# Mixture-of-experts stages: each row computed by its two experts alone, in blocks of 128 rows placed by expert

**Profile.** How to read it: one execution, slowest core, us unless ns; L and a number is a source line. 1 busy time by engine, 2 the same in 40 slices (tenths; PEclk the granted TensorE clock), 3 DMA queues, 4 the chain that set the end, 5 groups by cost and what they waited for, 6 DMA issues and landing times. The chain is left out here.

```text
span 2395.6 us, 39270 instructions
## 1 busy us (share of the span) xinstructions
PE 2098.3 (88%) x13282; PEld 1217.3 (51%) x13282; DVE 1504.1 (63%) x4621; ACT 1388.9 (58%) x2655; POOL 464.5 (19%) x687
## 2 busy tenths in 40 slices
PE   2599999996998999999934399999999799999997
PEld 1234333332776767676722143333333477777775
DVE  5688888891248778877886578888876122333331
ACT  2277778774555666665622167777757455555552
POOL 1032323222003211221122122223222100000000
PEclk9599999996999999999976569999969799999998
DMA  2313031202000000000000212121200200000001
GB/s 76 49 22 52 14 51 16 40 1 71 1 1 1 1 1 1 2 1 1 1 0 0 41 31 38 26 41 24 41 14 2 71 1 1 1 0 0 0 0 36
DMA packets 35847, 46.05 MB, mean 19 GB/s; under 512 B 7330, under 2 KB 26324, under 8 KB 35668
## 3 DMA queue, kind: packets, MB, share of 16 engines
q1 hardware_dynamic: 34448, 43.09, 9.6%
q10 hardware_dynamic: 1220, 0.68, 0.1%
HBM read 12.29 MB, written 2.10 MB: 6 GB/s over the span
## 5 line engine op out<-in xcount | busy, mean ns | idle before, releaser
L495 ACT ACTIVATE f_pt<-ps 128x512 f32<-128x512 f32 (+3 forms) x1536 | 658.9, 501 | 304.3 <-PE ps L448 295.6
L538 DVE CUSTOM_DVE_ANT_0 f_junk<-ps,sb_mask 128x256 bf16<-128x256 f32 (+3 forms) x1024 | 451.1, 486 | 121.8 <-PE ps L419 118.4
L933 ACT ACTIVATE f_experts_h<-ps,sb_fcols 128x512 f32<-128x512 f32 x512 | 334.5, 687 | 274.1 <-PE ps L831 270.5
L917 PE MATMUL ps<-f_w,f_experts_h 128*128 128x128 f32 x4096 | 490.0, 279 | 0.0
L917 PEld LDWEIGHTS ps<-f_w,f_experts_h 128*128 128x128 f32 x4096 | 479.9, 195 | 17.5 <-issue 13.2
L448 PE MATMUL ps<-f_qt,f_ka 32*128 32x512 f32 (+3 forms) x1536 | 453.4, 458 | 32.9 <-ACT f_pt L495 30.8
L831 PE MATMUL ps<-sb_ft,f_w 128*128 (+1 forms) x1024 | 467.3, 601 | 4.3 <-issue 2.2
L419 PE MATMUL ps<-f_ka,f_qs 32*128 32x512 f32 (+3 forms) x1536 | 354.7, 470 | 70.6 <-DMA f_ka<-f_raw 39.9
L1158 DVE SCALAR_TENSOR_TENSOR f_experts_acc<-ps,f_experts_shares,f_experts_acc 128x128 f32<-128x128 f32 x512 | 144.0, 344 | 382.7 <-PE ps L917 382.7
L462 PE MATMUL ps<-f_pt,f_va 128*9 128x512 f32 (+3 forms) x3072 | 350.2, 531 | 0.1
L544 DVE TENSOR_REDUCE f_partial<-ps 128x2 f32<-128x1024 f32 x256 | 309.5, 1219 | 31.0 <-PE ps L419 29.1
(11 more groups left out here) (136 smaller groups left out, 1805.2 us busy)
## 6 DMA issues: line engine op xcount, KB each, us to landing
f_qs<-f_hi SPq DMA_DIRECT2D x256, 32.0 KB
f_ka<-f_hi SPq DMA_DIRECT2D x256, 32.0 KB
f_w<-in_L_ffn_w SPq DMA_DIRECT2D x32, 256.0 KB, 5.4
f_xt<-sb_ft SPq DMA_DIRECT2D x8, 512.0 KB, 2.9
f_qs<-f_raw SPq DMA_DIRECT2D x128, 32.0 KB
f_ka<-f_raw SPq DMA_DIRECT2D x128, 32.0 KB
sb_x<-in_L_attn_q_x SPq DMA_DIRECT2D x4, 512.0 KB, 7.5
out_dram<-sb_x SPq DMA_DIRECT2D x1, 2048.0 KB, 8.7
```

The lines of the kernel that those rows point to most:

```text
L495: nc.scalar.activation(pt[:, slot(n, it.x), head_of(it, a), 0:width], bank(bank_at(it, a), width), ACT.Exp, scale=SCALE).then_inc(bank_don ...
L538: last = nc.vector.tensor_tensor_reduce(junk[:, it.du % 2, a, 0:width], ps[:, at + a * BANK:at + a * BANK + width], mask[:, BANK - width:B ...
L917: last = nc.tensor.matmul(ps[:, col:col + P], h1[:, (k - 1) % 2, c, t * P:(t + 1) * P], w2s[:, k - 1, c, :], start=c == 0, stop=c == FC - 1)
L933: nc.scalar.activation(h1[:, k % 2, c, :], bank(c), ACT.Gelu_apprx_tanh, bias=fcols[:, k * FC + c:k * FC + c + 1]).then_inc(s["gelu"], 1)
```

**Starting point.**

| quantity | value |
|---|---|
| median of 3 executions | 2392.85 us (2387.37 to 2396.99) |
| profiled execution | 2397.32 us, its span 2395.6 us |
| TensorE busy | 2098.3 us, 88% |
| VectorE busy | 1504.1 us, 63% |
| ScalarE busy | 1388.9 us, 58% |
| GpSimd busy | 464.5 us, 19% |
| mean granted TensorE clock | 0.913 of full |
| DMA | 46.05 MB, mean 19 GB/s |

**Computes.**

```python
B, S, D, H, E, K, F = (1, 128, 128, 16, 8, 2, 512)
...
h = layernorm(x + o, g1, b1)
probs = jax.nn.softmax(h @ wg, axis=-1)
topv, topi = jax.lax.top_k(probs, K)
topv = topv / topv.sum(-1, keepdims=True)
w = (topv[..., None] * jax.nn.one_hot(topi, E, dtype=h.dtype)).sum(-2)
h1 = jax.nn.gelu(jnp.einsum('bsd,edf->ebsf', h, w1) + bb1[:, None, None, :])
y = jnp.einsum('ebsf,efd->ebsd', h1, w2) + bb2[:, None, None, :]
moe = jnp.einsum('ebsd,bse->bsd', y, w)
return layernorm(h + moe, g2, b2)
...
x = x + 0.5 * _L0_ffn_ref(_layernorm(x, axis=-1), ...)
x = x + _L0_attn_ref(_layernorm(x, axis=-1), ...)
x = x + 0.5 * _L0_ffn_ref(_layernorm(x, axis=-1), ...)
```

**Modification.** The scores of the router are turned into positions. Groups of two quads (1024 rows) are routed at once; a row's two copies get slots in 23 blocks of 128, sorted by expert (16 blocks of rows and up to 7 of padding), from prefix counts made by small matmuls. GpSimd scatters the rows of h by indirect DMA to a table in DRAM (16 DMAs per group). For each of the 92 blocks of a stage SyncE reads the block's expert number, loads that expert's weights and biases (one row of 1156 floats per partition) from a DRAM table with a dynamic address into one of four buffers, and loads the block's rows. TensorE turns the rows, computes up and down, VectorE adds the bias, ScalarE's queue stores the result to DRAM, and GpSimd gathers the two results of each row by indirect DMA (8 DMAs per quad), which VectorE adds with their shares. The DRAM tables are filled during the first attention, from SyncE's queue. The two groups' routing at the start is ahead of the blocks; A, BB and C run two, three and four steps behind the blocks (before: one, two and three). The output is stored per quad instead of at once.

```diff
+ROWS = 128
+QUADS_OF = 2
+GROUPS_OF = QUAD // QUADS_OF
+TILES_OF = 4 * QUADS_OF
+PARTS = TILES_OF * P // ROWS
+BLOCKS = 2 * TILES_OF * P // ROWS + E - 1
+W2_AT, BB1_AT, BB2_AT = F, F + FC * D, F + FC * D + FC
+WIDE = BB2_AT + D
+FILLS = 1 + E + 1 + 1 + GROUPS_OF
...
+        def fill(sp):
+            sp.dma_start(weights[:, 0:F].rearrange("(e p) f -> e p f", p=P), w1).then_inc(s_fill, 16)
+            for e in range(E):
+                sp.dma_start(weights[e * P:(e + 1) * P, W2_AT:BB1_AT].rearrange("p (c d) -> p c d", c=FC),
+                             w2[e].rearrange("(c p) d -> p c d", p=P)).then_inc(s_fill, 16)
+            sp.dma_start(weights[:, BB1_AT:BB2_AT].rearrange("(e p) c -> p e c", p=P),
+                         fcols[:, 0:E * FC].rearrange("p (e c) -> p e c", e=E)).then_inc(s_fill, 16)
+            sp.dma_start(weights[:, BB2_AT:WIDE].rearrange("(e p) d -> e p d", p=P),
+                         bb2.rearrange("e (a d) -> e a d", a=1).to_broadcast([E, P, D])).then_inc(s_fill, 16)
+            for g in range(GROUPS_OF):
+                sp.dma_start(rows_in[g].rearrange("(a p) d -> p a d", p=P),
+                             mask[:, 0:P].rearrange("p (a d) -> p a d", a=1).to_broadcast([P, BLOCKS * ROWS // P, D])).then_inc(s_fill, 16)
...
+            FRONT_STEP = [-2, -1, 2, 4]
+            A, BB, C = QUADS_OF, QUADS_OF + 1, QUADS_OF + 2
+            SPAN = 13 if linear else QUADS_OF * LAST
+            KA = 0 if linear else 4
+            STEPS = range(FRONT_STEP[0], QUAD + (C if linear else A))
+            X_PLACES, T_PLACES, W_PLACES, Y_PLACES = 4, 3, 4, 3
+            UP_PLACES = 4 * BANK // (FC * ROWS)
...
+            jobs = {(n, k): [] for n in STEPS for k in range(LAST)}
+            for g in range(GROUPS_OF):
+                at = [(QUADS_OF * g + q, k) for q in range(QUADS_OF) for k in range(LAST)]
+                b0 = g * BLOCKS
+                for i in range(BLOCKS):
+                    where = jobs[at[i * SPAN // BLOCKS]]
+                    if i == 0:
+                        where += [("turn", b0), ("turn", b0 + 1)]
+                    where.append(("up", b0 + i))
+                    if i + 2 < BLOCKS:
+                        where.append(("turn", b0 + i + 2))
+                    if i:
+                        where.append(("down", b0 + i - 1))
+                    if i > 1:
+                        where.append(("store", b0 + i - 2))
+                last = b0 + BLOCKS - 1
+                jobs[at[min(SPAN, len(at) - 1)]] += [("down", last), ("store", last - 1)]
+                jobs[at[min(SPAN + 1, len(at) - 1)]].append(("store", last))
...
+                    sp.wait_ge(s_fill, 16 * FILLS)
+                    for b in range(TOTAL):
+                        g, i = divmod(b, BLOCKS)
+                        if i == 0:
+                            done(sp, "placed", g)
+                        done(sp, "y_made", b - W_PLACES)
+                        row = sp.value_load(table[0:1, b:b + 1], min_val=0, max_val=(E - 1) * P)
+                        sp.dma_start(wb[:, b % W_PLACES, :], weights[bass.ds(row, P), :]).then_inc(s[f"w_loaded{b % W_PLACES}"], 16)
+                        if i == 0:
+                            at_least(sp, f"sent{g}", 16 * 2 * TILES_OF)
+                        done(sp, "x_turned", b - X_PLACES)
+                        sp.dma_start(xb[:, b % X_PLACES, :, :],
+                                     rows_in[g][i * ROWS:(i + 1) * ROWS, :].rearrange("(j p) d -> p j d", p=P)).then_inc(s[f"x_loaded{b % X_PLACES}"], 16)
...
+                    def job(kind, b):
+                        if kind == "turn":
+                            at_least(pe, f"x_loaded{b % X_PLACES}", 16 * (b // X_PLACES + 1))
+                            done(pe, "xt_made", b - 1)
+                            for j in range(JT):
+                                col = TURN_BANK * BANK + j * P
+                                last = nc.tensor.transpose(ps[:, col:col + P], xb[:, b % X_PLACES, j, :], ident)
+                            last.then_inc(s["x_turned"], 1)
+                        if kind == "up":
+                            at_least(pe, f"w_loaded{b % W_PLACES}", 16 * (b // W_PLACES + 1))
+                            done(pe, "xt_made", b)
+                            done(pe, "gelu", b - UP_PLACES)
+                            for c in range(FC):
+                                col = UP_BANK * BANK + (b % UP_PLACES * FC + c) * ROWS
+                                last = nc.tensor.matmul(ps[:, col:col + ROWS], wb[:, b % W_PLACES, c * P:(c + 1) * P],
+                                                        xbt[:, b % T_PLACES, :], start=True, stop=True)
+                                if (c + 1) * ROWS % BANK == 0:
+                                    last.then_inc(s["up"], 1)
+                        if kind == "down":
+                            done(pe, "gelu", b)
+                            done(pe, "y_made", b - 1)
+                            for j in range(JT):
                                 for c in range(FC):
+                                    col, w_at = DOWN_BANK * BANK + j * P, W2_AT + c * D
+                                    last = nc.tensor.matmul(ps[:, col:col + P], h1[:, b % 2, c, j * P:(j + 1) * P],
+                                                            wb[:, b % W_PLACES, w_at:w_at + D], start=c == 0, stop=c == FC - 1)
+                            last.then_inc(s["down"], 1)
...
+                                if kind == "up":
+                                    done(act, "down", b - 2)
+                                    for c in range(FC):
+                                        done(act, "up", b * UP_BANKS + c * ROWS // BANK)
+                                        at, col = b % W_PLACES, UP_BANK * BANK + (b % UP_PLACES * FC + c) * ROWS
+                                        last = nc.scalar.activation(h1[:, b % 2, c, :], ps[:, col:col + ROWS], ACT.Gelu_apprx_tanh,
+                                                                    bias=wb[:, at, BB1_AT + c:BB1_AT + c + 1])
+                                    last.then_inc(s["gelu"], 1)
...
+                                if kind == "store":
+                                    done(act, "y_made", b)
+                                    g, i = divmod(b, BLOCKS)
+                                    act.dma_start(rows_out[g][i * ROWS:(i + 1) * ROWS, :].rearrange("(j p) d -> p j d", p=P),
+                                                  yb[:, b % Y_PLACES, :, :]).then_inc(s[f"y_stored{b % Y_PLACES}"], 16)
...
+                    def place_rows(g):
+                        done(dve, "ranked", g)
+                        c0, c1 = ring_bank("ranks", g) * BANK, TILES_OF * E
...
+                        nc.vector.tensor_tensor(took[:, :, :], slot1[:, :, :], each(first[:, :]), ALU.is_equal)
+                        mine_ = slice(g * TILES_OF, (g + 1) * TILES_OF)
+                        nc.vector.tensor_scalar(place[:, mine_, 0], first[:, :], 1.0, None, ALU.subtract)
+                        nc.vector.scalar_tensor_tensor(place[:, mine_, 1], both[:, :], 1.0, first[:, :], ALU.subtract,
+                                                       ALU.subtract).then_inc(s["placed"], 1)
...
+                    def combine(m):
+                        at_least(dve, f"gathered{m % 2}", 16 * 8 * (m // 2 + 1))
+                        dve.drain()
+                        for i in range(2):
+                            for t in range(4):
+                                T = 4 * m + t
+                                last = nc.vector.scalar_tensor_tensor(acc[:, m % 2, t, :], yab[:, m % 2, t, i, :], part[:, i, T:T + 1],
+                                                                      acc[:, m % 2, t, :] if i else o[:, T, :], ALU.mult, ALU.add)
+                            if i:
+                                last.then_inc(s["combined"], 1)
                             dve.drain()
...
+                    def results(b):
+                        done(dve, "down", b)
+                        if b >= Y_PLACES:
+                            at_least(dve, f"y_stored{b % Y_PLACES}", 16 * (b // Y_PLACES))
+                        nc.vector.tensor_tensor(yb[:, b % Y_PLACES, :, :], bank(DOWN_BANK, ROWS).rearrange("p (j d) -> p j d", j=JT),
+                                                wb[:, b % W_PLACES, BB2_AT:WIDE].rearrange("p (a d) -> p a d", a=1).to_broadcast([P, JT, D]),
+                                                ALU.add).then_inc(s["y_made"], 1)
...
+                    def send(g, tiles_):
+                        for t in tiles_:
+                            T = g * TILES_OF + t
+                            if t % 4 == 0:
+                                done(pool, "placed", g)
+                                done(pool, "h_ready", T // 4)
+                            for i in range(2):
```

(140 more changed lines are left out.)

640 lines of the change are left out of this document (322 added, 318 removed).

**Forecast.** The prediction took TensorE to bound the expert stages before, nearly so in the first, and weight loads to bind the blocks after. Its sum was 2393 - 160 (second stage) - 45 (first) + 25 (table filling) = 2213 us, range 2110 to 2330.

**Outcome.**

| quantity | before | after |
|---|---|---|
| median | 2390.11 us (2385.39 to 2396.99, 4 runs) | 3025.53 us (3013.78 to 3038.64, 4 runs) |
| span of the profiled execution | 2395.6 us | 3011.9 us |
| TensorE busy, mean granted clock | 2098.3 us, 0.913 | 1867.4 us, 0.736 |
| MB moved by DMA | 46.05 | 198.30 |

What follows compares the result with a forecast made beforehand.

Steps and rivals of the forecast that it cites:

- four buffers over a load, products, activations and result of about 11 us give 2.8 us a block: Second expert stage: four weight buffers share a block's latency of about 11 us, allowing 2.8 us a block; 3.0 taken.
- Traffic: Second expert stage: weights bind, 723 KB a block with rows and results, 2.4 us at full DMA use; 3.0 us taken.
- TensorE's work: Expert blocks: nine products of 0.12 us, 1.1 us a block, a stage 99 us instead of about 480.
- forecast of 366: Second expert stage: 276 us of blocks, 55 us ahead and 35 us behind make 366 us, 160 less.
- the gathering behind: End of the second expert stage: gathering and normalising after the blocks, 35 us.
- the routing ahead: Start of the second expert stage: routing and scattering ahead of the blocks, 55 us.
- The first expert stage was taken to gain 45 us: First expert stage: shorter steps, less two more pipeline steps and waits for gathers, leave 45 us less.
- the shorter steps: First expert stage: VectorE keeps about 60 us a quad, so steps fall only from 76 to about 68 us.
- VectorE pace the drain: First expert stage before the change, from 1200 us on without expert products: VectorE sets the pace, 50.5 of 60 us.
- Filling the DRAM tables: First attention: filling weight and row tables goes ahead of attention's loads in the same queue, 25 us more.
- The rival named for a slower kernel: Both expert stages: indirect transfers and weight stream serialise, 6 us a block, about 2480 us; chance of slower 0.08.

**Why the prediction was wrong.**

The prediction was 2213 us, a gain of 7%; the kernel took 3025.53 us, a loss of 27%.

**The main cause is a circular wait that allows one block in flight.** The change loads, for each block, the weights of its expert into one of four buffers and behind them the block's rows. SyncE may ask for the weights and, behind them, the rows of block b only when the result of block b-4 has freed a weight buffer, while TensorE's program turns the rows of block b before it computes the down products of block b-3. The whole latency (weights and rows 3.9 us, turn, down products, result, SyncE's reading and issuing) is paid for every one of 184 blocks: 7.35 us a block in the second expert stage. Requesting the rows two blocks earlier, with the same four buffers, bytes and products, took the kernel to 2398.34 us: 627 us less, nearly all of the 635 us that the change had cost. A fifth buffer, with the order unchanged, took it to 2491.81 us. With the rows early and six buffers, timed ten times, the kernel stood level with the one before (2393.28 us, ratio 1.003, interval 0.9986 to 1.0074): without the circle the change is no loss, but not the 7% gain either.

**The step that failed: "four buffers over a load, products, activations and result of about 11 us give 2.8 us a block".** It took the latency of a block, estimated at 11 us, and divided it by the number of weight buffers. The engines' program order decides how many buffers are in use at once: here the turn stands two blocks ahead of `up` and three ahead of the down product, so three of four buffers were spoken for and the divisor was one. With five buffers it would be two (7.35/2 = 3.7 us; measured 4.22 in the mean and 3.6 in the median), with six three (2.5 us allowed; measured 3.60 in the mean and 2.8 in the median). The Trainium skill, DMA: Bandwidth & Descriptors, section "Anatomy of one DMA — SWDGE (gpsimd) path", says that DMA engines do not wait on semaphores, but that the issuing sequencer waits before dispatch. The trace agrees: SyncE's own queue waited 487.8 us for results in 660 us, and each load behind that wait stood still with it.

**Traffic was named as what binds (2.4 us a block by full use of the DMA engines, 3.0 taken); it did not.** With 262 instead of 592 KB of weights a block, and the circle in place, the pace went from 7.35 to 6.24 us only, by the 1.1 us that the rows landed sooner. With the circle gone it went from 3.55 to 3.29 us, while TensorE's waits for weights fell from 38.6 to 10.2 us in the block part: the bytes have a small share there. The 2.4 us a block themselves were near: with the rows requested early the DMA share was 0.70 over blocks of 3.6 us, 2.5 us of work each.

**TensorE's work was taken at half its size.** The prediction had 0.12 us for a product of 128 columns and 1.1 us a block. In the trace each product with weights is two matmul records (the down products of the kernel before: 4096 records for 2 stages x 8 quads x 8 experts x 16 = 2048 products), so such a product occupies the engine for 0.24 us; the turn is one record. A block has 17 records, 2.0 us at the 0.12 us of a record, and not 1.1. Measured, with the routing and projections that run among the blocks: 228.02/92 = 2.5 us a block at a granted clock of 0.88 with the rows requested early, and 346.37/92 = 3.8 us at 0.63 in the change as it was. With the circle gone TensorE (228 of 331 us) and the DMA engines (0.70 of the time) are about equally busy, and neither is full.

**With the circle gone, the stage still missed its forecast.** With the rows requested early the second expert stage took 439 us, after 526 before and against a forecast of 366. Of these 73 us, 50 are the blocks: 3.55 us each against the 3.0 forecast. The median distance of two blocks was only 2.8 us. The first blocks of the third and of the fourth group came 20.6 and 19.4 us behind their predecessors, as SyncE waited 28.2 us for GpSimd's scattered rows of these two groups, and TensorE stood idle for 24.6 us of it: about half of the 50. The forecast counted the scattering only ahead of the blocks. Over the whole block part TensorE also waited 38.6 us for weights and 24.2 us for VectorE to take a result. No run removed the two gaps. Another 17 us are the gathering behind, 52 against 35 us; the routing ahead was right at 55 us.

**The first expert stage was taken to gain 45 us; it lost 71 even without the circle** (884 us with the rows requested early, 813 us before; 1158 us in the change as it was). That VectorE's work there hardly changes was right: 552.12 us before and 558.99 us in this kernel. What was mis-sized is the waiting around it. The part with expert products got shorter, from 629 us (572.7 to 1202.0) to 600 us (602.7 to 1202.2), a gain of 30 where the shorter steps were to give 8 x 8 = 64. The drain without expert products, from the last down product to the first probability-times-values product of the second attention, grew from 184 us (1202 to 1386) to 285 us (1202 to 1487), 101 us where the prediction left about 20 for it. Compared windows of the drain, kernel before and then the kernel with early rows:

```profile
1210.00:1360.00 150.00, 55.42 (x208) 35.28 (x206) 94.24 (x197) 27.60 (x41) 31.76 (x16) 0.64 0.06 11
```

```profile
1210.00:1455.00 245.00, 79.86 (x284) 50.27 (x282) 160.19 (x329) 49.99 (x71) 66.83 (x42) 0.64 0.04 10
```

In both, VectorE is busy for about two thirds (63% and 65%) and TensorE for a third. The prediction had VectorE pace the drain, by its first 60 us (50.5 us busy); over the whole drain no engine is full. By the program the new schedule leaves more to it, since the parts of the linear block run one step further behind the blocks; that each such step costs the linear block's latency is argued and not shown. VectorE also waited 67.9 us for gathered rows in this stage. Which share belongs to the later parts and which to the gathers was not separated; that the bytes have little part in it is shown by the 874 us with less than half of them.

**Filling the DRAM tables, taken at 25 us, was right:** the first attention ended 26.3 us later. It is not a longer wait for loads alone (TensorE waited 10.1 us for a load that it had not waited for before): between 120 and 180 us TensorE was granted 0.58 of its clock, where the kernel before had 0.92.

**The rival named for a slower kernel** was that the indirect transfers and the weight stream serialise block by block, at 6 us a block and 2480 us in all. Block by block was right, but the indirect transfers had little part in it: SyncE waited 20.8 us for scattered rows in the block part and 487.8 us for results, and early rows removed the loss with every indirect transfer in place. Its price was too low (7.35 us, and 8.7 us in the first stage, 795.0/91, with gaps of 35 and 40 us in it). So was its sum: 552 us of blocks with 55 ahead and 35 behind are 642 us, 116 above 526, which gives 2489 us with the 45 us gained in the first stage and the 25 us of filling, and more if the first stage is held up too. And the chance of 0.08 was far too small for a schedule whose depth had not been counted through.

**What to carry to other kernels.**

Count the prefetch depth in the program, not in buffers: for each load write down which event of which block allows its issue, and before which event of which block it is consumed in the engine's program order. The difference of the two block numbers is the number of blocks in flight: here the load of block b was released by result b-4 and needed before result b-3, so one. The whole latency divided by that number is the best pace that the loads allow. A small load behind a large one in the same issuing order inherits the large one's wait. Look at the single distances besides the mean pace: here two gaps of 20 us hid in a mean of 3.55 us. Check occupied time per product, not per record, before calling an engine free.

**What the runs showed of the hardware.**

A load of 64 KB issued 0.4 us behind one of 578 KB on the same queue landed in 3.5 us, behind one of 256 KB in 2.4 us; a store of 64 KB from another engine's queue landed in 1.9 us. A dynamic load cost SyncE about 0.7 us from the releasing result to its issue, of which reading the table took 0.27 us. The granted clock fell with the waiting and not with the amount of work: 346 us of TensorE work at 0.63 in 678 us, the same instructions 228 us at 0.88 in 331 us, so the waits that idled TensorE came with longer products inside the circle: four down products (eight records) took 2.05 us in a turn of the change (at 2705.5 us) and 1.06 us at 2200.7 us of the kernel with early rows. A product of 128 columns in f32 stood in the trace as two records of 0.12 us each, the turn of 128 rows as one.
